# Linear attention with an MLP on one core: block-turned unit vectors, projection quads of 16 matmuls, Newton's steps for the norms on VectorE

### What does this kernel compute?

```python
qkv = x @ Wqkv + bqkv
q, k, v = jnp.split(qkv, 3, axis=-1)            # 16 heads of 16
xn = x / jnp.maximum(jnp.linalg.norm(x, axis=-1, keepdims=True), 1e-12)   # of q and of k
proj = jnp.einsum('bhtd,rhdm->rbhtm', xn, omega)
arg = jnp.clip(proj * sqrt_2s - s, -20.0, 20.0)
feat = jnp.exp(arg) / np.sqrt(M) * sqrt(weight) # 64 features for each head
# in chunks of 128 tokens, causal:
ctx = jnp.einsum('bhtf,bhtfd->bhtd', q_ch, kv_cur)
den = jnp.maximum(jnp.einsum('bhtf,bhtf->bht', q_ch, k_cur), 1e-06)
attn = (ctx / den) @ Wout + bout
x = layernorm(x + attn)
h = s0 * [x, -x] @ (+1/-1 of k0); h = relu(h) * 2
h = s1 * h @ (+1/-1 of k1);       h = relu(h) * 2
x = layernorm(x + s2 * h @ (+1/-1 of k2))
```

### What was edited?

- x comes a second time from memory, in runs of 32 floats (xb), so that VectorE's transpose of 32x32 blocks makes xT; TensorE's turns of x and ScalarE's copies go.
- VectorE's transpose also turns the unit vectors; TensorE's turns through the ring and the three copies by VectorE and one by ScalarE go. In the new layout a partition group of 32 holds every fourth block of 32 tokens, and so a quad is 16 matmuls of 32 rows and 128 tokens in place of 4 of 512. Its banks are clipped and exponentiated into feat in blocks of 32 tokens.
- VectorE makes all of Newton's steps for the norms; GpSimd only multiplies.
- The sum of keys and values over a chunk is no longer accumulated in a PSUM bank of its own: each goes through the ring, and is copied (ScalarE, first chunk) or added (VectorE, the others) to the state, which is now 64 rows for each head of a pair, with no zeros. The output sums have two banks, one for each head of a pair.

```diff
--- before.py
+++ after.py
@@ -37,41 +37,40 @@
 
 
 RING = 4
-USE_XT = 0
 
 
 def use_qk(t):
-    return 2 + 2 * t
+    return 2 * t
 
 
 def use_v(t):
-    return 3 + 2 * t
+    return 1 + 2 * t
 
 
 QUADS = ((0, 0), (1, 0), (0, 1), (1, 1))
 
 
-def use_turn(w, half):
-    return 10 + w + 2 * half
-
-
-def use_feat(quad, g):
-    return 14 + 4 * quad + g
+def use_feat(quad, i):
+    return 8 + 4 * quad + i
 
 
 def use_score(c, half, odd):
-    return [(30, 32), (36, 38), (42, 44), (49, 51)][c][half] + odd
+    return [(24, 26), (30, 33), (37, 40), (45, 48)][c][half] + odd
 
 
 def use_kf(c, half):
-    return (34, 40, 47)[c] + half
+    return (28, 35, 43)[c] + half
+
+
+def use_sum(c):
+    return (32, 39, 47)[c]
 
 
 def use_proj(c):
-    return (46, 53, 54, 55)[c]
-
-
-BANK = [n % RING for n in range(56)]
+    return (42, 50, 51, 52)[c]
+
+
+BANK = [n % RING for n in range(52)] + [3]
 TURNS = [BANK.count(b) for b in range(RING)]
 NTH = [BANK[:n].count(BANK[n]) for n in range(len(BANK))]
 F_RING = 2
...
@@ -112,6 +110,7 @@
     assert TT == 4
     x_v = x.rearrange("b (t p) c -> b p t c", p=P)
     out_v = out.rearrange("b (t p) c -> b p t c", p=P)
+    x_blocks = x.rearrange("b (j t) (k i c) -> b i t k j c", t=32, k=KT, i=4)
 
     ctx = ExitStack()
     with ctx:
@@ -129,12 +128,13 @@
         wout_sb = sb("wout_sb", [P, KT, EMBED])
         bqkv_sb = sb("bqkv_sb", [P, 3 * EMBED])
         bout_sb = sb("bout_sb", [P, EMBED])
-        om = sb("om", [P, 2, P])
+        om = sb("om", [P, PAIRS, P])
         ident = sb("ident", [P, P])
         causal = sb("causal", [P, P])
         cst = sb("cst", [P, 48])
 
         x_land = sb("x_land", [P, TT, EMBED])
+        xb = sb("xb", [P, KT, T // 32, 32])
         xres = sb("xres", [P, TT, EMBED])
         xT = sb("xT", [P, KT, T])
         qk = sb("qk", [P, TT, 2 * EMBED])
@@ -144,11 +144,11 @@
         rn_t = sb("rn_t", [P, TT, 2 * HEADS])
         v = sb("v", [P, TT, PAIRS, 4 * HD])
         xn = sb("xn", [P, TT, 2 * EMBED])
-        xnT = sb("xnT", [P, 2, 2, T])
+        xnT = sb("xnT", [P, TT, 4, 4, 32])
         feat = sb("feat", [P, PAIRS, 2, T])
-        kf = sb("kf", [P, TT - 1, PAIRS, P])
-
-        state = sb("state", [P, PAIRS, 2, 2 * HD])
+        kf = sb("kf", [P, 2, PAIRS, P])
+
+        state = sb("state", [P, PAIRS, 2 * HD])
         probs = sb("probs", [P, 4, 4, P])
 
         num = sb("num", [P, 2, EMBED])
@@ -175,8 +175,7 @@
         ring = [ctx.enter_context(nc.psum_tensor(f"ring{i}", [P, 512], F32)) for i in range(RING)]
         fring = [ctx.enter_context(nc.psum_tensor(f"fring{i}", [P, 512], F32)) for i in range(F_RING)]
 
-        o_ps = ctx.enter_context(nc.psum_tensor("o_ps", [P, 4, P], F32))
-        s_ps = ctx.enter_context(nc.psum_tensor("s_ps", [P, 512], F32))
+        o_ps = [ctx.enter_context(nc.psum_tensor(f"o_ps{odd}", [P, 4, P], F32)) for odd in range(2)]
 
 
         wqkv_loaded = sem("wqkv_loaded")
...
@@ -265,17 +268,19 @@
 
         @block.sync
         def _(sp):
-            sp.dma_start(x_land[:, :, :], x_v[0]).then_inc(x_loaded, 16)
+            for i in range(4):
+                sp.dma_start(xb[32 * i:32 * i + 32, :, :, :], x_blocks[0, i]).then_inc(xb_loaded, 16)
             sp.dma_start(wqkv_sb[:, :, :], wqkv.rearrange("(k p) n -> p k n", p=P)).then_inc(wqkv_loaded, 16)
             sp.dma_start(bqkv_sb[:, :], bqkv.partition_broadcast(P)).then_inc(wqkv_loaded, 16)
 
+            sp.dma_start(x_land[:, :, :], x_v[0]).then_inc(x_loaded, 16)
             sp.wait_ge(om_cleared, 1)
-            for g in range(4):
+            for i in range(4):
                 for hl in range(2):
                     for r in range(R):
-                        at = 2 * HD * g + HD * hl
+                        at = 2 * HD * i + HD * hl
                         sp.dma_start(om[at:at + HD, :, FD * hl + M * r:FD * hl + M * (r + 1)],
-                                     omega[r].rearrange("(half g two) d m -> g two d half m", half=2, two=2)[g, hl]
+                                     omega[r].rearrange("(p two) d m -> two d p m", two=2)[hl]
                                      ).then_inc(om_loaded, 16)
             sp.dma_start(wout_sb[:, :, :], wout.rearrange("(k p) n -> p k n", p=P)).then_inc(w_loaded, 16)
             sp.dma_start(bout_sb[:, :], bout.partition_broadcast(P)).then_inc(w_loaded, 16)
@@ -286,11 +291,12 @@
                 sp.dma_start(col(SRAW + n), s.partition_broadcast(P)).then_inc(k_loaded, 16)
 
             def load(seq, turned, kept):
+                blocks = x_blocks[bass.ds(seq, 1)].rearrange("o i t k j c -> (o i) t k j c")
+                sp.wait_ge(x_turned, turned)
+                for i in range(4):
+                    sp.dma_start(xb[32 * i:32 * i + 32, :, :, :], blocks[i]).then_inc(xb_loaded, 16)
                 src = x_v[bass.ds(seq, 1)].rearrange("o p t c -> p (o t) c")
-
                 sp.wait_ge(xres_ready, kept)
-                for k in range(KT):
-                    sp.wait_ge(ring_filled[USE_XT + k], turned * TURNS[USE_XT + k] + 1)
                 sp.dma_start(x_land[:, :, :], src).then_inc(x_loaded, 16)
 
             def store(seq, made):
...
@@ -327,33 +333,16 @@
             step(nc.gpsimd.memset(col(THREE_HALVES), 1.5))
             for t in range(TT):
                 nc.gpsimd.memset(v[:, t, :, HD:3 * HD], 1.0).then_inc(consts_made, 1)
-            nc.gpsimd.memset(state[:, :, :, :], 0.0).then_inc(consts_made, 1)
-
-            def unit_vectors(a, base, halves=2):
-
-
-                steps = Steps(pool, p_step, base, P_STEPS * halves // 2)
-                for some, tiles in enumerate((range(TT // 2), range(TT // 2, TT))[:halves]):
-                    part = slice(tiles[0], tiles[-1] + 1)
-                    r, s, t = rn[:, part, :], ssq[:, part, :], rn_t[:, part, :]
-                    three_halves = col(THREE_HALVES).unsqueeze(2).to_broadcast([P, len(tiles), 2 * HEADS])
-                    pool.wait_ge(rn_guessed, (a * 2 + some + 1) * 2)
-                    for _ in range(3):
-                        steps.mark(nc.gpsimd.tensor_tensor(t, r, r, ALU.mult))
-                        steps.sync()
-                        steps.mark(nc.gpsimd.tensor_tensor(t, t, s, ALU.mult))
-                        steps.sync()
-                        steps.mark(nc.gpsimd.tensor_tensor(t, t, three_halves, ALU.add))
-                        steps.sync()
-                        steps.mark(nc.gpsimd.tensor_tensor(r, r, t, ALU.mult))
-                        steps.sync()
-                    for t in tiles:
-                        nc.gpsimd.tensor_tensor(
-                            xn[:, t, :].rearrange("p (h d) -> p h d", d=HD),
-                            qk[:, t, :].rearrange("p (h d) -> p h d", d=HD),
-                            rn[:, t, :].unsqueeze(2).to_broadcast([P, 2 * HEADS, HD]), ALU.mult
-                        ).then_inc(xn_ready, 1)
-                steps.close()
+
+            def unit_vectors(a):
+                for t in range(TT):
+                    if t % 2 == 0:
+                        pool.wait_ge(rn_made, a * 2 + t // 2 + 1)
+                    nc.gpsimd.tensor_tensor(
+                        xn[:, t, :].rearrange("p (h d) -> p h d", d=HD),
+                        qk[:, t, :].rearrange("p (h d) -> p h d", d=HD),
+                        rn[:, t, :].unsqueeze(2).to_broadcast([P, 2 * HEADS, HD]), ALU.mult
+                    ).then_inc(xn_ready, 1)
 
             def keep(a):
 
...
@@ -422,12 +411,6 @@
                 act.wait_ge(sq_used, a * TT + max(t - 1, 0))
                 act.activation(sq[:, t % 2, :], qk[:, t, :], ACT.Square).then_inc(sq_ready, 1)
 
-            def turned(w, half, a):
-                n = use_turn(w, half)
-                filled(act, n, a)
-                act.activation(xnT[:, w, half, :], ring[BANK[n]][:, :], ACT.Copy
-                               ).then_inc(ring_drained[BANK[n]], 1)
-
             def layernorm_out(f):
                 act.wait_ge(ln_scaled, f + 1)
                 for t in range(TT):
@@ -441,12 +424,6 @@
                 act.activation(inv_den[:, :], inv_den[:, :], ACT.Exp,
                                bias=col(LN_BIAS), scale=-1.0).then_inc(inv_guessed, 1)
 
-            def copy_in(a):
-                for k in range(KT):
-                    filled(act, USE_XT + k, a)
-                    act.activation(xT[:, k, :], ring[USE_XT + k][:, :], ACT.Copy
-                                   ).then_inc(ring_drained[USE_XT + k], 1)
-
             def sequence(f, a, following):
                 if f is not None and a is not None:
                     layernorm_out(f)
@@ -466,16 +443,14 @@
                     square(3, a)
                 if f is not None:
                     hidden_first(range(2, HT), f)
-                if a is not None:
-                    turned(0, 0, a)
                 if f is not None:
                     for m in (0, 1):
                         hidden(m, f)
```

(223 more changed lines are left out.)

### Where does the old version spend its time?

How to read it: one execution, slowest core, us unless ns; L and a number is a source line. 1 busy time by engine, 2 the same in 40 slices (tenths; PEclk the granted TensorE clock), 3 DMA queues, 4 the chain that set the end, 5 groups by cost and what they waited for, 6 DMA issues and landing times.

```text
span 1465.3 us, 33389 instructions
## 1 busy us (share of the span) xinstructions
PE 1406.9 (96%) x12928; PEld 876.6 (60%) x12928; DVE 1074.8 (73%) x2397; ACT 585.5 (40%) x1038; POOL 295.1 (20%) x528
## 2 busy tenths in 40 slices
PE   5999999999999999999999999999999999999977
PEld 3655747566574765747566574765747566574744
DVE  6867867778677777867778677777867778687763
ACT  1535352443425435352443425435352443425421
POOL 3330130403104040130403104040130403104010
PEclk8799999999999999999999999999999999999989
DMA  3000000000000000000000000000000000000000
GB/s 110 16 2 15 15 14 0 29 0 14 14 0 29 0 14 14 14 14 0 29 0 14 14 0 29 0 14 14 14 14 0 29 0 14 14 0 16 2 15 15
DMA packets 21971, 20.63 MB, mean 14 GB/s; under 512 B 3257, under 2 KB 21561, under 8 KB 21945
## 3 DMA queue, kind: packets, MB, share of 16 engines
q1 hardware_dynamic: 21536, 20.26, 4.3%
q10 hardware_dynamic: 408, 0.00, 0.0%
HBM read 11.87 MB, written 8.39 MB: 14 GB/s over the span
## 4 chain that ended last, share of the span: by engine, by line
PE 84%; DVE 10%; issue 3%; ACT 2%; DMA 0%; DVEq 0%; SPq 0%
PE fring L920 30%; PE ring L971 9%; PE fring L932 8%; PE ring L878 7%; PE ring L956 5%; PE o_ps L1000 5%; PE ring L1028 4%; PE s_ps L1018 3%; PE ring L981 3%; PE o_ps L1005 3%; PE fring L904 2%; DVE xnT L657 1%; PE o_ps L904 1%; ACT h L409 1%; PE s_ps L904 1%
## 5 line engine op out<-in xcount | busy, mean ns | idle before, releaser
L920 PE MATMUL fring<-h,w 128*128 128x512 f16 x2048 | 467.6, 379 | 0.0
L920 PEld LDWEIGHTS fring<-h,w 128*128 128x128 f16 x2048 | 193.0, 98 | 263.5 <-issue 45.5
L373 POOL TENSOR_TENSOR y<-y,mv 128x512 f32<-128x512 f32 x30 | 31.2, 1041 | 1004.4 <-DVE rs L818 932.0
L478 ACT ACTIVATE feat<-feat,cst 128x512 f32<-128x512 f32 x256 | 184.2, 722 | 109.7 <-DVE feat L778 109.7
L664 DVE TENSOR_TENSOR probs<-ring,causal 128x512 f32<-128x512 f32 x256 | 162.9, 683 | 84.7 <-PE ring L971 84.7
L598 DVE SCALAR_TENSOR_TENSOR h<-fring,h 128x512 f16<-128x512 f32 x192 | 130.7, 687 | 106.8 <-ACT h L409 104.8
L778 DVE TENSOR_SCALAR feat<-ring,cst 128x512 f32<-128x512 f32 x256 | 189.5, 803 | 13.6 <-PE ring L956 13.6
L878 PE MATMUL ring<-wqkv_sb,xT 128*128 128x512 f32 (+1 forms) x512 | 178.8, 499 | 3.3 <-DMA bqkv_sb<-in_bqkv 2.1
L409 ACT ACTIVATE h<-fring 128x512 f16<-128x512 f32 x192 | 113.4, 591 | 89.8 <-PE fring L920 61.5
L971 PE MATMUL ring<-feat 64*128 64x128 f32 x2048 | 147.8, 286 | 0.1
L878 PEld LDWEIGHTS ring<-wqkv_sb,xT 128*128 128x128 f32 x512 | 95.4, 193 | 81.2 <-issue 67.8
(11 more groups left out here) (125 smaller groups left out, 1748.7 us busy)
## 6 DMA issues: line engine op xcount, KB each, us to landing
x_land<-in_x SPq DMA_DIRECT2D x16, 512.0 KB, 3.5
out<-y SPq DMA_DIRECT2D x16, 512.0 KB, 2.9
h<-in_k SPq DMA_DIRECT2D x1, 1024.0 KB, 8.2
wqkv_sb<-in_Wqkv SPq DMA_DIRECT2D x1, 768.0 KB, 6.1
h<-in_k SPq DMA_DIRECT2D x1, 512.0 KB, 6.0
bqkv_sb<-in_bqkv SPq DMA_DIRECT2D x1, 384.0 KB, 6.7
om<-in_omega SPq DMA_DIRECT2D x16, 4.0 KB, 3.6
wout_sb<-in_Wout SPq DMA_DIRECT2D x1, 256.0 KB, 2.9
```

What stands on the lines that cost most here:

```text
L478: act.activation(feat[:, 4 * half + g, w, :], feat[:, 4 * half + g, w, :], ACT.Exp, bias=col(BIAS_K if w else BIAS_Q)).then_inc(feat_ready, 1)
L920: ins = mm(fring[n % F_RING][:, :], w1[:, k, m * P:(m + 1) * P], h0[:, k, part, :], start=(k + part == 0), stop=(k == HT - 1 and part == 1))
```

### How fast was the old version?

| | before |
|---|---|
| median of 3 runs | 1466.11 us (1465.7 to 1466.64) |
| the profiled execution's own time | 1467.09 us |
| its span | 1465.3 us |
| granted TensorE clock, mean | 0.983 |
| PE busy | 1406.9 us (96%), 12928 matmul records |
| PEld busy | 876.6 us (60%) |
| DVE busy | 1074.8 us (73%) |
| ACT busy | 585.5 us (40%) |
| POOL busy | 295.1 us (20%) |

### Faster or slower?

The kernel now needs 1.3% more time.

The changed kernel takes 1485.22 us (median of 4 runs, 1483.68 to 1486.24) against 1465.9 us: ratio 1.0131, 95% interval 1.0113 to 1.0148. It is slower by 19 us. The forecast was 1464 us.

What follows compares the result with a forecast made beforehand. The prediction took TensorE, busy 96% of the span, to set the pace. It summed -0.7 us per sequence, times 15, about -10 us, with 8 us more at the start, to net -2 us: 1464 us, 8 in 10 between 1444 and 1488.

Steps and rivals of the forecast that it cites:

- the wait was priced at full clock: First hidden layer: TensorE's wait for VectorE's low half of h grows by about 3.4 us per sequence; no clock term.
- The size of the wait: Newton's rounds ahead of the low half of h: twice nine steps of 0.21 us, 1.9 us each time; wait grows 3.4 us.
- The turns of x and of the unit vectors: Taken off TensorE per sequence: 8 and 16 turns, 0.87 + 1.74 us, and the 1.01 us wait behind them.
- The state matmuls: Half-height tiles can run in two row groups at once; of 2.6 us per sequence, 0.9 us comes back.
- The quads: Each quad goes from 8 matmul records to 32 shorter ones: 0.1 us more per quad, 0.4 us in all per sequence.
- The way named as the strongest to the other side: Quad weight loads don't overlap (0.7 us more per quad) or block turns outgrow their gap; 2 us more per sequence, 1494 us.
- The sum without the clock: Per loop sequence: -0.87 - 1.74 - 1.0 - 0.9 + 3.4 + 0.4 = -0.7 us.
- the forecast's other terms: Per sequence, all but the 3.4 us of added wait: -0.87, -1.74, -1.0, -0.9 and +0.4 us.
- The start: x's first load (3.5 us), cut into 128-byte runs ahead of the weights, may take 8 us longer; first projection waits; paid once.

### Why was the prediction wrong?

- **The main cause.** Newton's steps for the norms now run on VectorE ahead of the low halves of the activations, which TensorE needs next. TensorE waits 1.17 us ahead of the first hidden layer and 2.59 us inside it, in each sequence, where it waited 0.40 us. Behind the longer wait its granted clock is at 0.50 for some 3.4 us in 8 of 14 sequences of the loop. With those steps alone put back on GpSimd, in all sequences but the first, the kernel took 1418.2 us, against 1485.2 us with them on VectorE and 1466 to 1467 us before the change. So they cost 67 us, and the other parts of the change gain 49 us.
- **The step that failed: the wait was priced at full clock.** The prediction had TensorE wait 3.4 us more for each sequence, all inside the first hidden layer, and it put nothing for the clock: it took the matmuls behind the wait as unchanged. TensorE waits 1.17 + 2.59 - 0.40 = 3.36 us more, in two places, and the stretches around them grew by 1.32 + 2.18 = 3.50 us. But the matmuls behind the longer wait often ran at the lower level. A sequence with a drop took 1.4 to 1.7 us more than one without; the eight in the loop cost 12.8 us and the one behind the same wait in the start about 1.5 us, so 14 us of the 16.7 us between the two profiled executions. Two runs bear out that the wait brings the drop. With one round of Newton less, the waits were 0.40 and 1.80 us, the clock never fell in the loop, and the kernel took 1445.7 us. The kernel before, with nothing but VectorE kept busy at the same places, waited 2.4 and 3.2 to 3.4 us and had one or two drops in every sequence.
- The Trainium skill, "TensorE: Matmul & The Clock Gate", Part 1, says that the throttled level is the default and that activity releases it, and that the same kernel can show different numbers of slow matmuls from run to run. This trace agrees on the two levels (0.50 and 1.00 in the rows) and is uneven even within one execution: the same wait of 2.58 to 2.59 us is followed by a drop in eight loop sequences and by none in six.
- **The size of the wait, right in part by luck.** Each set of Newton's steps was priced at 1.9 us, nine steps of 0.21 us, and 3.4 of the 3.8 us for two sets were charged to TensorE. The steps followed each other at 0.26 us, so a set took 2.34 us and both 4.7 us, yet TensorE's waits grew by 3.36 us only. The clamp ahead of the second set gave back 0.46 us (0.20 us in place of 0.66); what took up the rest was not traced.
- **The turns of x and of the unit vectors, right.** They were to give back 0.87 us and 1.74 us with the 1.01 us wait behind them. The two stretches shrank by 0.87 and 2.83 us. The six block turns on VectorE took 0.67 to 0.69 us each and fitted where it had been idle.
- **The state matmuls, mis-sized.** Half-height tiles were to save 0.9 us. In the two chunks that are followed by another, half a chunk of output sums with its state matmuls took 0.95 to 0.96 us in place of 1.01 to 1.02, four times in a sequence; the last chunk took 1.90 us in place of 1.89. That is some 0.2 us, and the stretch that holds them shrank by only 0.14 us.
- **The quads, nearly right.** They were to cost 0.4 us for each sequence; the four of them, with the hidden layer between, cost 0.14 us. Sixteen matmuls (32 records) take 1.10 to 1.11 us where four of four times the columns (8 records) took 1.07 to 1.08. The way named as the strongest to the other side, weight loads that don't overlap across row groups at 0.7 us for a quad, did not happen. The Trainium skill, "TensorE: Matmul & The Clock Gate", Part 3, says that weight loads overlap with matmuls in flight where their row groups differ; these rows agree, as 32 weight loads of 195 ns each in the mean fit into a quad of 1.11 us.
- **The sum without the clock.** It was -0.7 us for a sequence and measured -0.20 us; most of the difference is the state matmuls. With the steps back on GpSimd a sequence took 84.2 us, 3.7 us less than before, where the forecast's other terms make 4.1 us less. Even a perfect sum of this kind would have been 14 us off, and without the drops the kernel would still have taken about 1471 us, no less than before (an estimate: 1485.2 less the 14.3 us of the nine drops behind the wait of 2.59 us).
- **The start, mis-sized.** The load of x in runs of 128 bytes was to delay the first projection by 8 us. It started at 10.86 us in place of 8.56, 2.3 us later, and waited last for the bias, whose load was issued at 5.13 us in place of 1.83, behind those of x. By the first quad that was gone (33.52 us against 33.43), since TensorE waits for the unit vectors there in both. The first quad of the second sequence came 5.0 us later all the same, for other reasons: the second quad waited 2.87 us in place of 0.48 for VectorE, Newton's steps brought their wait of 2.59 us, and the clock was low for 6.8 us longer.

What makes the clock fall behind one wait and not behind another is not settled. The longest waits of TensorE in the loop, and how often the clock fell behind them:

| kernel | wait, us | drops |
|---|---|---|
| before the change | 1.01 | 0 of 14 |
| changed, with two rounds of Newton's steps | 1.80 | 0 of 14 |
| changed, with the second set of steps behind the low halves | 1.97 | 12 of 14 |
| changed | 2.59 | 8 of 14 |
| before, with VectorE kept busy | 2.4 and 3.2 to 3.4 | 4 and 14 of 14 |

The length of the wait alone does not order them: behind 1.97 us, ahead of the quad, the clock fell oftener than behind 2.59 us inside the layer. The kernel with the second set moved took 1473.5 us.

### What carries over to other kernels?

A wait of the busiest engine is not paid only by its length: look at the granted clock behind it, and give a new wait of a few microseconds on TensorE a surcharge from the profile's own rows, here 1.4 to 1.7 us on top of some 3.8 us of waits, in 8 of 14 sequences. Small dependent steps are cheap in busy time (Newton's 18 steps are 4 us of an 88 us sequence) but costly where the engine has something behind them in its program that the bottleneck needs (67 us here). Move them to an engine with nothing urgent, as GpSimd here, and compare periods in the loop one by one, since a mean hides that some of them have a second cost.

### What did the runs show of the hardware that was not expected?

- VectorE's steps of 128x64 in float32 took 226 ns with GpSimd idle, and 336 to 361 ns by their medians, up to 367, in the kernel where GpSimd had dependent steps of 292 to 319 ns of its own beside them; GpSimd's were no longer than in the kernel before (293 to 322 ns). The Trainium skill, "SBUF — State Buffer", section "SBUF: two separate sides", says that the two engines share a pair of ports as an exclusive lock; the longer steps on VectorE fit that, though no run here tested the lock by itself.
- In the same way one clamp of the squared norms (128x64) took 0.65 us beside GpSimd's multiply of the unit vectors (from 691.21 to 693.28 us), and 0.20 us in the changed kernel, where GpSimd was idle at that place. Here are the two, from the timeline of VectorE with Newton's steps on GpSimd, and in the changed kernel:

```profile
692.69 0.65 DVE L620 TENSOR_SCALAR ssq<-ssq 128x64 f32<-128x64 f32 x1
```

```profile
723.16 0.20 DVE L602 TENSOR_SCALAR ssq<-ssq 128x64 f32<-128x64 f32 x1
```

- Reading x a second time in runs of 128 bytes delayed nothing in the loop: packets under 512 bytes went from 3257 to 71352, and the time of all the hardware queue's packets from 4.3% to 8.2% of the 16 engines' span. A block turn of 128x512 floats on VectorE took 0.67 to 0.69 us, as long as the copy of that size had (0.68 us).
